# Two reorderings between the attention part and the expert part: one VectorE operation earlier, TensorE passes around the gate logits in another order

## The diff under test

The eps of the first half (tiles 0 and 1) is added before `attend(2)` and no longer after it. On TensorE, the two high passes of the second half of the shared product and of the first gate product come before `logits(1)`, those of the first up product after it, and the three low passes of the second half come last. The instructions are the same ones, and one wait is written in that the low part implied before.

```diff
             attend(0)
             attend(1)
             spread2(0)
+            plus_eps2(0)
             attend(2)
-            plus_eps2(0)
             attend(3)
             spread2(1)
             plus_eps2(1)
...
             logits(0)
             for out_, first, _done in first_products:
                 low_pass(out_, first, piece(0))
+            pe.wait_ge(s["xft_hi_set"], 2)
+            for out_, first, _done in first_products[:2]:
+                high_passes(out_, first, piece(1))
             logits(1).then_inc(s["logit_ps"], 1)
+            high_passes(first_products[2][0], first_products[2][1], piece(1))
             for out_, first, done in first_products:
-                high_passes(out_, first, piece(1))
                 low_pass(out_, first, piece(1)).then_inc(s[done], 1)
```

## The program it belongs to

```python
x = x + attention(layernorm(x))      # tanh scores, exp, cumulative sums over the tokens
y = layernorm(x)                     # (x - mean) / sqrt(var + 1e-5)
# mixture of experts on y: 16 experts, the best 8 of each token, and one shared expert
logits = l2norm(y) @ l2norm(gate_w).T
topk_scores, topk_idx = top_k(sigmoid(logits), 8)
topk_w = topk_scores / sum(topk_scores)
combine = sum(one_hot(topk_idx, 16) * topk_w[..., None], axis=1)
g, u = y @ w_gate[e], y @ w_up[e]                     # for every expert e
routed = sum over e of combine[e] * ((silu(g) * u) @ w_down[e])
shared = silu(y @ sw_gate) * (y @ sw_up) @ sw_down
out = x + routed + shared
```

## The kernel as it stood

| | before |
|---|---|
| time, median of 2 | 46.57 us (46.48 to 46.66) |
| the profiled execution's own time | 46.3 us |
| its span, slowest core | 44.5 us |
| PE (TensorE) busy | 39.4 us, 89% |
| DVE (VectorE) busy | 28.5 us, 64% |
| POOL (GpSimd) busy | 27.2 us, 61% |
| ACT (ScalarE) busy | 23.3 us, 52% |
| PE on the chain that ended last | 87% of the span |

### Profiler output for the unedited kernel

How to read it: one execution, slowest core, us unless ns; L and a number is a source line. 1 busy time by engine, 2 the same in 40 slices (tenths; PEclk the granted TensorE clock), 3 DMA queues, 4 the chain that set the end, 5 groups by cost and what they waited for, 6 DMA issues and landing times.

```text
span 44.5 us, 746 instructions; the slowest of 8 cores (43.8 to 44.5 us)
## 1 busy us (share of the span) xinstructions
PE 39.4 (89%) x232; PEld 31.4 (70%) x232; DVE 28.5 (64%) x105; ACT 23.3 (52%) x49; POOL 27.2 (61%) x36
## 2 busy tenths in 40 slices
PE   0999997999999999959999999999999999999300
PEld 0333455897977996739997788688977989899100
DVE  2108898905847479995269999899914954685300
ACT  0057407666509999236659297196606759053100
POOL 3922968241500996879400299999999999990000
PEclk9999999999999999999999999999999999999999
DMA  0189599998300000000000000000000000000060
GB/s 0 37 302 178 100 367 235 265 285 285 129 7 0 0 15 7 0 0 0 0 0 0 0 0 0 0 0 0 0 0 0 0 0 15 0 0 0 17 218 0
DMA packets 1667, 2.74 MB, mean 62 GB/s; under 512 B 336, under 2 KB 1248, under 8 KB 1664
## 3 DMA queue, kind: packets, MB, share of 16 engines
q1 hardware_dynamic: 1056, 2.29, 18.3%
q10 hardware_dynamic: 608, 0.40, 2.8%
HBM read 2.44 MB, written 0.26 MB: 61 GB/s over the span
## 4 chain that ended last, share of the span: by engine, by line
PE 87%; ACT 2%; DVE 2%; issue 1%
PE bank L650 13%; PE bank L782 10%; PE bank L786 9%; PE bank L783 9%; PE bank L667 5%; PE bank L856 5%; PE bank L830 4%; PE bank L852 4%; PE bank L853 4%; PE bank L673 4%; PE bank L754 2%; PE bank L733 2%; PE bank L728 2%; PE bank L659 2%; PE bank L718 2%; PE bank L680 2%
## 5 line engine op out<-in xcount | busy, mean ns | idle before, releaser
L389 POOL TENSOR_TENSOR h_lo<-hfull,h_hi 128x512 fp32r<-128x512 f32 x7 | 8.8, 1299 | 0.1
L354 POOL TENSOR_TENSOR gu_lo<-gu,gu_hi 128x256 fp32r<-128x256 f32 (+1 forms) x9 | 6.1, 701 | 4.1 <-DVE xw L485 2.7
L782 PE MATMUL bank<-xft_hi,gu_hi 128*128 128x512 f32 (+1 forms) x20 | 7.5, 378 | 0.6 <-ACT xft_hi L288 0.6
L650 PE MATMUL bank<-warm 128*128 128x512 bf16 x16 | 6.7, 568 | 1.2 <-DVE warm L395 1.2
L783 PE MATMUL bank<-xft_hi,gu_lo 128*128 128x512 f32 (+1 forms) x20 | 7.2, 361 | 0.0
L786 PE MATMUL bank<-xft_lo,gu_hi 128*128 128x512 f32 (+1 forms) x20 | 7.0, 364 | 0.0
L294 ACT ACTIVATE silu<-bank 128x512 f32<-128x512 f32 x8 | 4.7, 595 | 3.1 <-PE bank L786 3.0
L573 DVE TENSOR_TENSOR hfull<-prod,bank 128x512 f32<-128x512 f32 x7 | 4.7, 684 | 2.2 <-PE bank L830 2.2
L298 ACT CAST h_hi<-hfull 128x512 fp32r<-128x512 f32 x7 | 4.2, 618 | 2.0 <-DVE hfull L573 1.9
L377 POOL TENSOR_TENSOR dn_lo<-dn,dn_hi 128x640 fp32r<-128x640 f32 (+1 forms) x2 | 2.8, 1438 | 3.7 <-DVE comb_hl L613 3.7
L568 DVE TENSOR_TENSOR prod<-silu,bank 128x512 f32<-128x512 f32 x7 | 4.8, 685 | 0.1
(11 more groups left out here) (125 smaller groups left out, 83.8 us busy)
## 6 DMA issues: line engine op xcount, KB each, us to landing
gu<-gate_up SPq DMA_DIRECT2D x1, 576.0 KB, 7.2
dn<-down_w SPq DMA_DIRECT2D x1, 576.0 KB, 8.4
gu<-gate_up SPq DMA_DIRECT2D x1, 512.0 KB, 5.1
xin<-x SPq DMA_DIRECT2D x2, 128.0 KB, 2.7
xin<-x ACTq DMA_DIRECT2D x2, 128.0 KB, 2.9
select_f<-pair_select SPq DMA_DIRECT2D x1, 128.0 KB, 8.2
out_t<-result_t ACTq DMA_DIRECT2D x1, 128.0 KB, 2.0
out_t<-result_t SPq DMA_DIRECT2D x1, 128.0 KB, 2.1
```

What stands on the lines that cost most here:

```text
L354: nc.gpsimd.tensor_tensor(gu_lo[:, cols], gu[:, cols], word(gu_hi[:, cols]), ALU.subtract).then_inc(s["gu_lo_set"], 1)
L389: nc.gpsimd.tensor_tensor(h_lo[c][:], hfull[c][:], word(h_hi[c][:]), ALU.subtract).then_inc(s["h_lo_pool"], 1)
L650: mm(bank[free][:], warm[:], warm[:].unsqueeze(1).broadcast_to([P, TILES, P]), start=True, stop=True)
L782: mm(out_[:, tokens], gu_hi[:, cols], xft_hi[:, tokens], start=True, stop=False)
```

## On the chip

Run time went up by 1.5%.

| | before | after |
|---|---|---|
| time, median | 46.38 us (10 runs) | 47.07 us (11 runs) |
| ratio to before, 95% interval | | 1.0151 (1.0103 to 1.0198) |
| first attention tile on VectorE to the end of TensorE's last pass, median of eight cores | 25.73 us | 26.33 us |

The change makes the kernel slower, by 0.70 us (46.38 x 0.0151), with an interval of 0.48 to 0.92 us: clear of the noise, and under 2%. In the profiled execution of after, core 0 got its input late (VectorE waits 1.54 us there for the second half of it, and the first attention tile starts at 16.98 us, on the other cores at 15.52 to 16.13), so the spans, 46.0 against 44.5 us, are not compared. The stretch in the last line of the table begins behind that wait, and it differs by at most 0.06 us from core to core.

What follows compares the result with a forecast made beforehand. The prediction took one chain with next to no slack, from the second half's logits through VectorE and GpSimd to TensorE, as the bound. It summed 46.57 + 0.47 = 47.04 us, the eps at nothing, range 46.75 to 47.30 us.

Steps and rivals of the forecast that it cites:

- TensorE gains nothing from another order of its passes: TensorE where the change acts: busy almost without a gap, so moving its passes about gives it nothing.
- The logits become 0.47 us later: Second half's logits on TensorE: four high passes put ahead, 0.12 us each, make them 0.47 us later, near enough.
- Nothing on the way absorbs it: Logits to end: the 0.47 us passes through routing weights, split of down weights and low parts to TensorE, full thereafter.
- That GpSimd might run quicker: GpSimd's 25 to 32 us: runs quicker once VectorE's routing work moves, gives 0.47 us back, 46.6 us; no separate chance.
- The eps is worth nothing either way: First half's earlier eps on VectorE: small gain from GpSimd's earlier power, perhaps as much lost waiting; put at nothing.
- the wait for the statistics: VectorE, eps right behind the statistics: may cost as much in a wait as the earlier power gains, 0.02 us at most.
- the 0.02 us of gain: GpSimd's earlier first power: worth 0.02 us at most, since the scaling using it stands behind the second half's eps.
- the 0.24 us forecast: GpSimd's first power: the earlier eps lets it start at about 17.05 instead of 17.29 us.
- A second wait of TensorE: TensorE waiting for VectorE's first products, added to the first wait: some 47.6 us; slower by over 2% had chance 0.13.

## Afterwards

### Why the prediction was right, but for one term

The forecast was 47.04 us from 46.57 us, 0.47 us more; measured were 47.07 us and a ratio of 1.0151 (1.0103 to 1.0198) to 46.38 us, 0.70 us more, with 0.60 us of it seen in the traces between the attention and the last pass. The main cause is the one forecast: four passes of the second half that need only the high part of its input were put ahead of the second half's logits and made them 0.48 us later, and that came out at the end nearly in full. With the passes reordered alone the kernel took 1.0105 (1.0070 to 1.0141) times as long as before, 0.46 us more in the trace.

That 47.04 and 47.07 us lie so close is in part luck: the kernel before measured 0.19 us less than the 46.57 us from which the forecast started, and the change cost 0.23 us more than the 0.47 us forecast, 0.14 of it by the eps.

- **TensorE gains nothing from another order of its passes, and behind the first low pass of the down products it is full up to the end.** Right: the new order brought no time back, and from that low pass to its last pass TensorE took 9.06 us before and 9.05 after.
- **The logits become 0.47 us later.** Right: the sum over them starts 2.90 us after the first expert pass, before the change 2.42 us.
- **Nothing on the way absorbs it.** Right: routing weights 3.23 us before and after, GpSimd's work from the split of the down weights to the first low part 5.80 and 5.79 us, then TensorE's wait. That GpSimd might run quicker, the way out that the forecast named, did not happen. With part of GpSimd's work left out of the changed kernel (the low parts of half the expert pairs' down weights), its ratio to before fell from 1.0151 to 1.0015 (0.9965 to 1.0065) and TensorE's wait for the low part was gone; the same cut in the kernel before gave only 0.9943 (0.9898 to 0.9987). Between the two kernels so cut 0.32 of the 0.60 us were left in the traces, 0.14 of the eps and 0.18 of the passes. So it is GpSimd's lateness that sets the 0.46 us; without it the new order costs 0.18.
- **The eps is worth nothing either way.** This is the step that failed: the term was sized at 0 and is 0.14 us. With the earlier eps alone the first scaling comes 0.13 us and the last pass 0.14 us later behind the first attention tile (25.87 against 25.73 us); the timed ratio, 1.0012 (0.9973 to 1.0051), is too coarse to show it. The forecast saw that the earlier power could not be used, since the scaling stands behind the second eps, and it named the wait for the statistics, but set it against the 0.02 us of gain without sizing it. The power itself came 0.12 us earlier (1.36 us after the first attention tile, before 1.48), and not the 0.24 us forecast, since the eps ahead of it stood waiting. The size of the wait stood in VectorE's timeline of before:

```profile
16.46 0.43 DVE L401 BATCH_NORM_STATS2 bn<-att 128x6 f32<-128x256 f32 x1
16.80 0.33 DVE L513 SCALAR_TENSOR_TENSOR att<-bank,inv_den,xin 128x128 f32<-128x128 f32 x1
17.06 0.16 DVE L406 TENSOR_SCALAR var_eps<-bn 128x2 f32<-128x2 f32 x1
17.12 0.34 DVE L513 SCALAR_TENSOR_TENSOR att<-bank,inv_den,xin 128x128 f32<-128x128 f32 x1
17.50 0.43 DVE L401 BATCH_NORM_STATS2 bn<-att 128x6 f32<-128x256 f32 x1
17.96 0.17 DVE L406 TENSOR_SCALAR var_eps<-bn 128x2 f32<-128x2 f32 x1
```

Behind the first statistics an attention tile that does not need them starts after 0.34 us; behind the second the eps, which waits for them, starts after 0.46 us. The tile had filled that gap of 0.12 us. With the eps in its place the statistics stand 1.18 us apart and no longer 17.50 - 16.46 = 1.04 us. The same trace has such a pair of other, smaller operations:

```profile
19.55 0.17 DVE L557 CAST gwt_hl<-bank 128x16 fp32r<-128x16 f32 x1
19.63 0.17 DVE L558 COPY gwt_unit<-bank 128x16 f32<-128x16 f32 x1
19.83 0.18 DVE L560 TENSOR_TENSOR gwt_hl<-gwt_unit,gwt_hl 128x16 fp32r<-128x16 f32 x1
```

The copy does not need the cast and starts 0.08 us after it; the subtraction waits for the copy and starts 0.20 us after that, again 0.12 us more. The Trainium skill, VectorE: DVE Perf Modes, section "The DRAIN you can't avoid", reports that eight copies take equally long with a semaphore after each and with one at the end. No run here takes a semaphore away; the 0.12 us of this trace stand where the next operation waits for the result of the one just ahead.

- **A second wait of TensorE, for VectorE's first products, added to the first, would bring 47.6 us.** A second wait came, though for another engine: TensorE's third gate product waits for ScalarE's first SiLU, which comes behind the later logits, and loses 0.2 us in all. But it adds nothing to the time: it lies ahead of the wait for GpSimd on the same engine, so the longer of the two counts. TensorE's standstill there grew from 0.11 to 0.35 us, and 0.2 + 0.24 us is about the 0.46 us. In the two kernels with part of GpSimd's work left out, where only the shorter wait is left, 0.18 us of the 0.46 remain.

The two parts sum to 0.46 + 0.14 = 0.60 us, inside the interval of 0.48 to 0.92 us. The 0.1 us by which the 0.70 us lie higher are not explained by the traces; they are within the interval.

### What to carry to other kernels

An engine that is busy all the time still has an order, and the order decides when the others get their input: look for the engines that stand idle until one of its results comes, and follow them to the place where it waits for them in turn. Here that second place showed a tenth of a microsecond of waiting before the change, and of 0.48 us of delay 0.46 came out at the end. And two operations on VectorE where the second needs the first's result were better with an independent one between them, by 0.12 us here; the gap to be filled can be read from the same pair elsewhere in the trace.

### What the hardware showed that was not expected

- A wait of TensorE cost more than its own length here. Start to start, the two low passes of the first down product took 0.34 us after a wait and 0.23 us without it, on every core; the first pass of 512 columns after the wait for SiLU took 0.31 us, where 0.23 is usual. When part of GpSimd's work was left out of the kernel before and a wait of some 0.1 us went, the last pass came 0.19 us earlier, 0.11 of it behind the start of the low passes.
- A wait for the statistics just ahead on the same engine cost VectorE 0.12 us (0.46 to 0.47 against 0.34 to 0.35 us from start to start, on all eight cores of the kernel before); in the kernels with the earlier eps the first scaling comes 0.13 to 0.14 us later in the median.
